# Late layer norms on VectorE, fewer products of zeros, and row products ahead of the second score pair in a two-layer attention and expert kernel

**Profiler page.** How to read it: one execution, slowest core, us unless ns; L and a number is a source line. 1 busy time by engine, 2 the same in 40 slices (tenths; PEclk the granted TensorE clock), 3 DMA queues, 4 the chain that set the end, 5 groups by cost and what they waited for, 6 DMA issues and landing times. The chain is left out here.

```text
span 1565.5 us, 29045 instructions
## 1 busy us (share of the span) xinstructions
PE 1431.8 (91%) x10488; PEld 521.8 (33%) x10488; DVE 1151.1 (74%) x2727; ACT 1069.1 (68%) x1650; POOL 445.7 (28%) x941
## 2 busy tenths in 40 slices
PE   3799999999999999998999989999999998998494
PEld 2232233323222222332433333433333332444263
DVE  3878788778899989899976757799888898500200
ACT  2166666766678887776898655678888876886163
POOL 5410005202410000332421431155232052133538
PEclk8589999999999999999999897999999999999598
DMA  4410010101010001101010100010100100001000
GB/s 132 120 55 17 19 44 17 57 17 33 16 57 16 16 17 31 36 25 30 14 57 20 35 15 16 6 37 15 57 4 23 30 14 13 4 3 27 7 1 14
DMA packets 49246, 45.58 MB, mean 29 GB/s; under 512 B 19216, under 2 KB 33488, under 8 KB 49104
## 3 DMA queue, kind: packets, MB, share of 16 engines
q1 hardware_dynamic: 46272, 42.34, 10.3%
q10 hardware_dynamic: 2832, 1.40, 0.3%
HBM read 23.38 MB, written 20.19 MB: 28 GB/s over the span
## 5 line engine op out<-in xcount | busy, mean ns | idle before, releaser
L742 DVE TENSOR_REDUCE mx<-PS 128x1 f32<-128x512 f32 x1280 | 808.2, 684 | 107.6 <-PE PS L536 101.0
L937 ACT ACTIVATE PR<-PS 128x1024 f32<-128x1024 f32 (+3 forms) x679 | 625.8, 932 | 233.1 <-PE PS L552 117.0
L576 PE MATMUL PS<-PR,vsb 128*32 128x512 f32 (+3 forms) x3584 | 449.2, 574 | 0.0
L536 PE MATMUL PS<-K,Q 24*128 24x512 f16 (+3 forms) x1792 | 405.9, 375 | 24.8 <-DMA K<-k_st 11.1
L552 PE MATMUL PS<-Q,K 27*128 27x512 f16 (+3 forms) x1792 | 333.8, 369 | 28.5 <-DVE mx L742 12.4
L739 DVE CUSTOM_DVE_ANT_0 masked<-PS,causal 128x384 bf16<-128x384 f32 (+3 forms) x512 | 227.5, 487 | 78.8 <-PE PS L536 77.0
L536 PEld LDWEIGHTS PS<-K,Q 24*128 24x128 f16 x1792 | 106.2, 91 | 425.0 <-issue 155.3
L939 ACT ACTIVATE PR<-PS 128x512 f32<-128x512 f32 (+3 forms) x217 | 121.6, 561 | 82.7 <-PE PS L552 48.2
L1122 POOL TENSOR_TENSOR acc<-acc,ys 128x256 f32<-128x256 f32 x128 | 92.4, 731 | 282.2 <-ACT ys L1014 236.2
L552 PEld LDWEIGHTS PS<-Q,K 27*128 27x128 f16 x1792 | 86.7, 91 | 250.3 <-issue 101.5
L668 PE MATMUL PS<-xTm,w 128*128 128x512 f32 x256 | 146.1, 655 | 0.4 <-DVE mx L742 0.2
(11 more groups left out here) (124 smaller groups left out, 992.5 us busy)
## 6 DMA issues: line engine op xcount, KB each, us to landing
q_st<-part SPq DMA_DIRECT2D x24, 256.0 KB, 3.0
Q<-q_st SPq DMA_DIRECT2D x128, 48.0 KB
K<-k_st SPq DMA_DIRECT2D x124, 48.0 KB
k_st<-part SPq DMA_DIRECT2D x21, 256.0 KB, 3.8
o_st<-OS SPq DMA_DIRECT2D x256, 18.0 KB
oT<-o_st SPq DMA_DIRECT2D x8, 512.0 KB, 4.5
X<-in_L_attn_x_dram SPq DMA_DIRECT2D x4, 512.0 KB, 8.3
Q<-m_st SPq DMA_DIRECT2D x128, 6.0 KB
```

The costliest lines, as they stand in the source:

```text
L536: nc.tensor.matmul(bank[:, 0:width], q[rows, qt * P:(qt + 1) * P], k[rows, half * CH:half * CH + width], start=True, stop=True).then_inc(v ...
L576: ins = nc.tensor.matmul(PS[32 * h:32 * h + 32, AC, o:CH], vsb[j % VRING][:, kt, 9 * head:9 * head + 32], PR[t % PRING][:, h, o:CH], start ...
L742: V.tensor_reduce(top, bank[:, 0:width], AX.X, ALU.max, negate=True).then_inc(vector_taken, 1)
L937: A.activation(to[:, 2 * g:2 * g + 2, o:CH], PS[:, lo:hi + 1, o:CH], ACT.Exp).then_inc(scalar_taken, 1)
```

**Old kernel.**

| | before |
|---|---|
| time, median of 3 runs | 1567.43 us (1567.27 to 1573.04) |
| profiled execution, its own time | 1567.3 us |
| span of that execution | 1565.5 us |
| TensorE busy | 1431.8 us, 91% |
| VectorE busy | 1151.1 us, 74% |
| ScalarE busy | 1069.1 us, 68% |
| GpSimd busy | 445.7 us, 28% |
| mean granted TensorE clock | 0.938 |
| granted clock, 200 to 300 us and 900 to 1000 us | 0.97 and 0.88 |
| products of zeros | 340, in 170 steps |
| root of GpSimd for four tiles of a late norm | 1.02 us |

**Computes.**

```python
def _attn(x, Wq, bq, Wk, bk, Wv, bv, ln_g, ln_b, Wo, bo):        # first attention, causal
    q, k, v = x @ Wq + bq, x @ Wk + bk, x @ Wv + bv               # 16 query heads of 8, 4 key/value heads
    ...
    attn = softmax(where(causal, q k^T / sqrt(8), -1e10))
    out = attn v
    out = (out - mean) * rsqrt(var + 1e-5) * ln_g + ln_b
    return out @ Wo + bo

def _ffn(src, ...):                                               # second attention, all keys, then experts
    x = _ln(src + attention(src), ln1_g, ln1_b)                   # 16 heads of 8
    gates = softmax(x @ gW + gb)                                  # 8 experts, the two best are weighted
    h = relu(einsum('nd,edf->enf', x, W1) + b1)                   # every expert is computed for every token
    y = einsum('enf,efd->end', h, W2) + b2
    return _ln(x + einsum('ne,end->nd', w, y), ln2_g, ln2_b)

x = x + _layernorm(_attn(_layernorm(x), ...))
x = x + _layernorm(_ffn(_layernorm(x), ...))                      # x: 4 batches x 1024 tokens x 128, float32
return x
```

**Modification.** Four things are changed together. The row products of the second half of a step are issued before the second score pair, where they came after it. The two banks of a score pair are booked, signalled and freed each by itself; where the two don't lie side by side, each exponential waits for its own product alone and frees its own bank. Steps of causal units get one product of zeros in place of two; of the 170 steps with such products 97 are causal. The nine layer norms planned at step 426 or later (those behind the experts of batches 2 and 3, and the norm ahead of the experts of batch 3) are computed on VectorE, with only the reciprocal square root on GpSimd.

```diff
@@ -200,6 +200,11 @@
 
+
+LATE = [piece for t in sorted(PLAN.side) for piece in PLAN.side[t] if t >= LAST - LEAD and piece[2].startswith("ln")]
+late_no = {piece: i for i, piece in enumerate(LATE)}
...
-    def product(self, piece, reader, count, making, reading):
+    def take(self, piece, reader, of):
         no = scalar_no if reader == "scalar" else vector_no
         no[piece] = len(no)
+        HELD[piece] = [self.holder[k] for k in of if self.holder[k] is not None]
+        HOME[piece] = list(of)
+        for k in of:
+            self.holder[k] = (reader, no[piece])
+
+    def read(self, reader, of, reading):
+        self.clock[reader] = max(self.clock[reader], self.clock["PE"] + HANDOVER) + reading
+        for k in of:
+            self.free[k] = self.clock[reader]
+
+    def best_run(self, count):
         runs = [range(k, k + count) for k in range(POOL_BANKS - count + 1)]
-        first = min(runs, key=lambda run: (max(self.free[k] for k in run), sum(self.free[k] for k in run)))
-        if piece[0] == "T":
-            any_two = sorted(sorted(range(POOL_BANKS), key=lambda k: (self.free[k], k))[:count])
-            at = [max(self.clock["PE"], max(self.free[k] for k in of) + HANDOVER) for of in (first, any_two)]
-            if at[1] + APART < at[0]:
-                first = any_two
-                reading += APART
-        start = max([self.clock["PE"]] + [self.free[k] + HANDOVER for k in first])
-        self.clock["PE"] = start + making
-        self.clock[reader] = max(self.clock[reader], self.clock["PE"] + HANDOVER) + reading
-        HELD[piece] = [self.holder[k] for k in first if self.holder[k] is not None]
-        HOME[piece] = list(first)
-        for k in first:
-            self.free[k], self.holder[k] = self.clock[reader], (reader, no[piece])
+        return min(runs, key=lambda run: (max(self.free[k] for k in run), sum(self.free[k] for k in run)))
+
+    def product(self, piece, reader, count, making, reading):
+        of = self.best_run(count)
+        self.clock["PE"] = max([self.clock["PE"]] + [self.free[k] + HANDOVER for k in of]) + making
+        self.take(piece, reader, of)
+        self.read(reader, of, reading)
+
+    def transposed(self, t, g, making, reading):
+        side_by_side = list(self.best_run(2))
+        any_two = sorted(range(POOL_BANKS), key=lambda k: (self.free[k], k))[:2]
+        at = [max(self.clock["PE"], max(self.free[k] for k in of) + HANDOVER) for of in (side_by_side, any_two)]
+        apart = at[1] + APART < at[0]
+        of = any_two if apart else side_by_side
+        for hp in range(2):
+            self.take(("T", t, g, hp), "scalar", [of[hp]])
+        self.clock["PE"] = at[apart] + making
+        if apart:
+            for k in of:
+                self.read("scalar", [k], (reading + APART) / 2)
+        else:
+            self.read("scalar", of, reading)
...
     return STEPS[ORDER[u][0]][s][1] != 0
+
+
+def fills(t):
+
+    return 1 + ORDER[AT[t - 1][0]][0]
 
...
     if -1 <= t_ < LAST - 1:
-        banks.product(("T", t_ + 1, 1), "scalar", 2, 0.16 * width_of(t_ + 1) / CH, 0.2 + 0.73 * width_of(t_ + 1) / CH)
+        banks.transposed(t_ + 1, 1, 0.16 * width_of(t_ + 1) / CH, 0.2 + 0.73 * width_of(t_ + 1) / CH)
     for piece_ in side(t_):
...
-        elif stage_.startswith("ln"):
+        elif stage_.startswith("ln") and piece_ not in late_no:
             ln_no[piece_] = len(ln_no)
             banks.work("vector", 2.3 if len(piece_) == 3 else 1.2)
     if filled(t_):
-        banks.work("PE", 0.43)
-    if -1 <= t_ < LAST - 1:
-        banks.product(("T", t_ + 1, 0), "scalar", 2, 0.16 * width_of(t_ + 1) / CH, 0.2 + 0.73 * width_of(t_ + 1) / CH)
+        banks.work("PE", 0.22 * fills(t_))
     if -LEAD <= t_ < LAST - LEAD:
         u_, s_ = AT[t_ + LEAD]
         for r_ in range(2, 4):
             width_ = ROWSOF[ORDER[u_][0]][4 * s_ + r_][2] / CH
             banks.product(("row", u_, 4 * s_ + r_), "vector", 1, 0.08 * width_, 0.1 + 0.53 * width_)
+    if -1 <= t_ < LAST - 1:
+        banks.transposed(t_ + 1, 0, 0.16 * width_of(t_ + 1) / CH, 0.2 + 0.73 * width_of(t_ + 1) / CH)
...
+        def normed(eng, piece):
+
+            if piece in late_no:
+                wait(eng, late_done, late_no[piece] + 1)
+            else:
+                wait(eng, norm_done, ln_no[piece] + 1)
...
-                of = new_banks(("T", t, g))
                 diagonal = a == 0 and kt // 4 == c
                 q, k = QB[u % QRING], KB[u % QRING]
+                of = []
                 for hp in range(2):
                     rows = slice(32 * (2 * g + hp), 32 * (2 * g + hp) + ROWS + MROWS)
+                    of += new_banks(("T", t, g, hp))
                     ins = nc.tensor.matmul(PS[:, of[hp], o:CH], k[rows, kt * P:(kt + 1) * P],
                                            q[rows, c * CH + o:(c + 1) * CH],
                                            start=True, stop=not diagonal)
+                    if not diagonal:
+                        ins.then_inc(scalar_ready, 1)
                 if diagonal:
                     for part in (lower, upper):
                         for hp in range(2):
                             rows = slice(64 * hp, 64 * hp + 64)
                             ins = nc.tensor.matmul(PS[:, of[hp], o:o + P], part[rows, 0, :],
                                                    part[rows, 1, :], start=False, stop=part is upper)
-                ins.then_inc(scalar_ready, 1)
+                            if part is upper:
+                                ins.then_inc(scalar_ready, 1)
...
-                wait(pe, scalar_taken, scalar_no[("T", t, 0)] + 1)
+                wait(pe, scalar_taken, scalar_no[("T", t, 0, 1)] + 1)
...
-            def add_zeros():
-
-                for _ in range(2):
+            def add_zeros(t):
+
+                for _ in range(fills(t)):
                     nc.tensor.matmul(PS[:, AC, :], zeros[:, 0:P], zeros[:, :], start=False, stop=False,
                                      skip_group_check=True)
...
                 _, b, stage = piece[:3]
                 if stage == "ft":
-                    wait(pe, norm_done, ln_no[("moe", b, "ln4")] + 1)
+                    normed(pe, ("moe", b, "ln4"))
                     transposes(new_banks(piece), XF).then_inc(scalar_ready, 1)
...
                 if filled(t):
-                    add_zeros()
+                    add_zeros(t)
+                if rows:
+                    row_pair(t, 2)
                 if -1 <= t < LAST - 1:
                     scores(t + 1, 0)
-                if rows:
-                    row_pair(t, 2)
                 if 1 <= t <= LAST:
                     values(t - 1)
...
+            def late_normalise(piece, x, tiles):
+
+                of = slice(tiles.start, tiles.stop)
+                for t in tiles:
+                    ins = V.bn_stats(late_st[:, t, :], x[:, t * D:(t + 1) * D])
+                ch.link(ins)
+                for t in tiles:
+                    ins = V.bn_aggr(late_mv[:, t, :], late_st[:, t, :])
+                ch.link(ins)
+                V.tensor_scalar(late_var[:, of], late_mv[:, of, 1], EPS, 1.0, ALU.add, ALU.mult).then_inc(late_spread, 1)
+                dve.wait_ge(late_root, late_no[piece] + 1)
+                for t in tiles:
+                    ins = V.tensor_scalar(x[:, t * D:(t + 1) * D], x[:, t * D:(t + 1) * D], late_mv[:, t, 0:1],
+                                          late_rstd[:, t:t + 1], ALU.subtract, ALU.mult)
+                ch.link(ins)
+
+            def late_gain(x, g_s, b_s, n):
+
+                ch.link(V.tensor_tensor(spread(x), spread(x), each(g_s, n), ALU.mult))
+                return V.tensor_tensor(spread(x), spread(x), each(b_s, n), ALU.add)
+
+            def late(piece):
+                _, b, stage = piece[:3]
+                if stage == "ln4":
+                    taken(("moe", b, "w", 1))
+                    late_normalise(piece, XF, range(NT))
+                    late_gain(XF[:, :], l1g_s, l1b_s, NT).then_inc(late_done, 1)
+                    return
+                c = piece[3]
+                x = acc[:, of_tiles(c)]
+                if stage == "ln5":
+                    dve.wait_ge(summed, expert_no(b, E * c + E - 1, 1) + 1)
+                    late_normalise(piece, acc, range(4 * c, 4 * c + 4))
+                    late_gain(x, l2g_s, l2b_s, 4).then_inc(late_done, 1)
+                else:
+                    normed(dve, ("moe", b, "ln5", c))
+                    late_normalise(piece, acc, range(4 * c, 4 * c + 4))
+                    V.tensor_tensor(x, x, X[:, b, of_tiles(c)], ALU.add).then_inc(late_done, 1)
...
                 for piece in side(t):
-                    if piece[0] == "prep":
+                    if piece in late_no:
+                        late(piece)
+                    elif piece[0] == "prep":
                         project(piece)
                     else:
...
-                ready(("T", t, g))
```

(22 more changed lines are left out.)

**Effect.** The changed kernel takes 1522.74 us (median of 4 runs, 1521.52 to 1530.73), the kernel before 1570.24 us beside it (4 runs).

The account below looks back on a forecast made before the run. It took VectorE and TensorE to hold each other up through the middle, and the tail to be a plain chain. Gains of 10 + 5 + 8.5, less some 5 us, made about 18 us: 1549 us, range 1530 to 1567 us.

Parts of the forecast that it names:

- The direction: Whole kernel: faster by over 0.5% at chance 0.7, within 0.5% at 0.2, slower at 0.1.
- the total of the tail: Tail, a plain chain: the norms at the end and the norm before XF together save 8.5 us.
- a tenth of VectorE's 107.6 us: Middle, before the unmasked row maxima: row products issued earlier regain 10 us of VectorE's idle time.
- The wait of 0.43 us: Ordinary causal step: TensorE waits 0.43 us for a bank that VectorE freed, behind two products of zeros.
- a deduction of 5 us for later scores and handovers: Taken off the summed gains: some 5 us lost to later scores and handovers.
- a quarter of 20 us: Causal steps: 97 products of zeros fewer save 20 us of TensorE time, of which a quarter, 5 us, counts.
- the way to the slower side: Causal steps: granted clock falls from 0.97 towards 0.88 and ScalarE starves; some 30 us, ending near 1580 us.
- The two norms at the end: Tail, first statistics of the last half to its store: 15.5 us becomes about 11, 4.5 us less.
- The norm ahead of the experts: Before the transposes of XF, where TensorE idles 18.5 us: the norm on VectorE gains about 4 us.
- the other late norms: Late norms outside the tail's chain: they run beside a busy TensorE and give nothing.

**Why the prediction was wrong.**

The direction held, and so did the total of the tail, but the gain was 47 us and not 18.

The main cause of the outcome is the new order in the causal steps, and it acts in TensorE, not through VectorE. In the 128 diagonal steps the old order put the mask products between the second score pair and the row products, so that the rows ran alone, 0.32 us for 512 columns. Now they stand next to score products of other heads, which use other rows of the array, and start 0.01 us from them. In causal batch 3, where the granted clock was 0.90 before and after, this shows as 171.6 us before and 160.7 after (163.9 with the new order and the banks booked in pairs). With only the old order put back the kernel took 1553.6 us in place of 1522.7; with the old order and two products of zeros it took 1559.4 us against 1517.2 us with the new order and the same zeros. With the new order but rows of the same heads beside the scores, so that rows and scores cannot overlap, it took 1615.4 and 1627.4 us. Some of these losses came with a lower granted clock (0.90 to 0.91 in the last case against 0.93); the starts of the products, and full batch 2 at the full clock (204.0 us against 195.4), show the overlap without it.

The step of the prediction that failed is this: "I count about a tenth of VectorE's 107.6 us as regained: 10 us." It looked for the worth of the new order in VectorE's waits. Those waits did fall by 9.4 us, but idle time of VectorE is not time of the kernel, and that this number came near is luck. The 107.6 us also belong to the unmasked maxima alone; the waits before the masked ones fell by 22.8 us. The wait of 0.43 us that the prediction gave to TensorE was one of its weight loads: TensorE itself was at work on the two products of zeros (0.61 us from 248.72) and started the scores at 249.27 without a wait. What the prediction did not read from the timeline is that TensorE had work standing alone in each diagonal step. That rows came sooner is not what helped: with the zeros put between rows and scores they were issued sooner still, and the kernel took 1551.0 us. The term was mis-sized, 10 us where undoing it costs 25 us by the ratios to the kernel before, and 31 us by the medians.

The booking of banks one by one had no term at all, beyond a deduction of 5 us for later scores and handovers. With the pairs booked together again the kernel took 1543.0 us, 15 us more by the ratios and 20 us by the medians. It belongs to the order: in full batch 2, at the full clock, the new order with paired banks took 202.5 us where the kernel before took 196.5, and with the finer booking it is 195.4 us; with the old order the finer booking gave some 2 us outside the tail. As one part works only through the other, what each loses when it alone is undone (25 and 15 us by the ratios, 8 us for the tail) need not add up to 47 us, and that it nearly does shows nothing.

Of the fewer zeros the prediction counted a quarter of 20 us, 5 us. Where the clock stood at its full level it was right to count so little: 2.4 us of 8.4 for 40 products. Over the whole kernel it was the wrong sign or nothing: with all zeros back it took 1517.2 us, not slower. What was named as the way to the slower side, a lower granted clock with fewer zeros, did come in causal batches 1 and 2, 0.90 and 0.88 in place of 0.96 and 0.97 with two zeros, but the two batches took some 7 us more than with two zeros, and not 30.

The tail was forecast 8.5 us shorter and became 8.4 us shorter, and that this is so close is partly luck. The two norms at the end gave 5.8 us rather than 4.5: four aggregates take 0.38 us and not the 0.87 us at which they were priced, while four scalings take 1.11 us, and the forecast had rounded up. The norm ahead of the experts cut TensorE's wait by 8.7 us, twice the forecast, but only 4.2 us of it arrive, because the other late norms, which were to give nothing, now stand ahead in VectorE's queue and cost TensorE a wait of 5.6 us where it had one of 1.3 us. The experts between took 1.7 us longer.

The range was too narrow for three changes in the middle of which two, the order and the booking, had not been priced from a step's timeline.

**What to carry to other kernels.**

When small products use only some rows of the array, look at what stands next to what: a product in other rows is nearly free beside it, and products that together use all rows, put between the two, make both stand alone. Read that from the start times in a step's timeline, not from busy shares, which showed TensorE at 91% and 92% before and after. And when two parts of a change concern the same ring of banks, price them together: here the new order made a full batch 6 us longer with banks booked in pairs, and 1 us shorter with banks booked one by one.

**What the runs showed of the hardware.**

That neighbours in the array matter so much was not expected: scores start 0.12 us behind 256 columns of rows of the same heads, and 0.01 us behind rows of other heads. "TensorEngine Tiling (Array Packing)" in the Trainium skill, section "Key Properties", states that a change of the tiling mode drains TensorE, and masks of 64 rows between products of 24 and 27 rows are such a change. The numbers fit: with the zeros put between rows and scores the same 256 columns, behind the masks and ahead of products that use all 128 rows, took 0.22 us for themselves, 0.10 us more than the 0.12 us of the lost overlap; that these 0.10 us are such a drain is not shown.

Products that change nothing can pay for themselves, and the clock is the likely way. The kernels with one and with two of them in each light causal step differ in nothing else but the bank plan made for them: in four executions each the mean granted clock was 0.924 to 0.931 with one and 0.938 to 0.946 with two, and the time was not longer with two. In the profiled executions the difference lies in causal batches 1 and 2, 0.90 and 0.88 against 0.96 and 0.97, between the levels of 1.2 and 2.4 GHz; by estimate from these, (1 - 0.90) x 2 x 131.8 = 26 us of batch 1 were at the lower level against 10 us, for 3.3 us of time. The number of zeros does not settle it alone: with one product of zeros and the banks booked in pairs batch 1 had 0.97 and took 126.0 us. Why the clock fell just there and not in batch 0, where it stood at 1.00 with either number, stays open, as does why the order gave so little in those two batches.
